# Eight-core attention and FFN kernel: order of the opening products, value-weight loading, and the last output block

**Trace summary.** How to read it: one execution, slowest core, us unless ns; L and a number is a source line. 1 busy time by engine, 2 the same in 40 slices (tenths; PEclk the granted TensorE clock), 3 DMA queues, 4 the chain that set the end, 5 groups by cost and what they waited for, 6 DMA issues and landing times.

```text
span 1447.8 us, 31390 instructions; the slowest of 8 cores (1439.5 to 1447.8 us)
## 1 busy us (share of the span) xinstructions
PE 1416.1 (98%) x12652; PEld 1055.7 (73%) x12652; DVE 755.4 (52%) x1075; ACT 355.5 (25%) x472; POOL 70.9 (5%) x134
## 2 busy tenths in 40 slices
PE   6999999999999999999999999999999999999997
PEld 3877887866666778888646888745888745888743
DVE  6887664554344233757413666513675613565713
ACT  5543432311111111323201222201232301232201
POOL 0000000000000000000002000002000002000002
PEclk9999999999999999999999999999999999999999
DMA  9467854798464047998779555779655679655544
GB/s 283 158 136 250 247 179 137 174 286 233 125 166 129 17 148 176 268 262 238 217 215 278 165 154 152 204 206 281 182 149 155 177 228 296 178 159 147 150 127 145
DMA packets 82319, 274.28 MB, mean 189 GB/s; under 512 B 9345, under 2 KB 9601, under 8 KB 78466
## 3 DMA queue, kind: packets, MB, share of 16 engines
q1 hardware_dynamic: 65810, 195.46, 45.0%
q0 software_dynamic: 14496, 73.41, 19.9%
q10 hardware_dynamic: 1872, 3.41, 0.8%
HBM read 222.43 MB, written 68.68 MB: 201 GB/s over the span
## 4 chain that ended last, share of the span: by engine, by line
PE 85%; DMA 5%; DVE 3%; issue 3%; ACT 1%; SPq 1%; POOL 1%; DVEq 0%; POOLq 0%; ACTq 0%
PE ps L521 84%; DMA sx<-x 3%; DMA wst_scr<-tb 2%; PE ps L646 1%; PE ps L529 1%; SPq L370 1%; ACT xt L1306 0%; DMA xt<-x 0%; POOL out L514 0%; POOL sx L498 0%; DVE st L865 0%; DVE st L866 0%; DVE fh L1232 0%; DVE fh L1234 0%; ACT xr L1288 0%
## 5 line engine op out<-in xcount | busy, mean ns | idle before, releaser
L521 PE MATMUL ps<-xs,ring 128*128 128x256 f16 x5376 | 588.5, 273 | 5.9 <-DVE fh L1220 2.7
L521 PEld LDWEIGHTS ps<-xs,ring 128*128 128x128 f16 x5376 | 525.5, 98 | 69.1 <-issue 7.4
L521 PE MATMUL ps<-ring,hA_hi 128*128 128x512 f16 x672 | 254.7, 379 | 0.0
L521 PE MATMUL ps<-ring,hA_lo 128*128 128x512 f16 x672 | 254.7, 379 | 0.0
L521 PE MATMUL ps<-xr,wqh 128*128 128x128 f16 x1728 | 146.9, 219 | 0.0
L521 PE MATMUL ps<-xr,wql 128*128 128x128 f16 x864 | 145.7, 219 | 0.0
L521 PEld LDWEIGHTS ps<-xr,wqh 128*128 128x128 f16 x1728 | 133.5, 98 | 2.9
L521 PEld LDWEIGHTS ps<-ring,hA_lo 128*128 128x128 f16 x672 | 65.8, 98 | 78.8
L521 PEld LDWEIGHTS ps<-ring,hA_hi 128*128 128x128 f16 x672 | 65.8, 98 | 78.8
L1288 ACT ACTIVATE hA_hi<-fh 128x1536 f16<-128x1536 f32 (+1 forms) x48 | 81.2, 1693 | 50.7 <-DVE fh L1165 50.7
L521 PE MATMUL ps<-pT_hi,v_hi 128*128 128x128 f16 x544 | 92.0, 219 | 0.0
(11 more groups left out here) (165 smaller groups left out, 1537.1 us busy)
## 6 DMA issues: line engine op xcount, KB each, us to landing
ring<-wst_scr SPq DMA_DIRECT2D x252, 512.0 KB, 4.2
xs_scr<-xr POOLq DMA_DIRECT2D x8, 1792.0 KB, 6.8
xs<-xs_scr POOLq DMA_DIRECT2D x8, 1792.0 KB, 16.7
pb<-wprep POOLq DMA_DIRECT2D x13, 1024.0 KB, 9.7
wst_scr<-tb SPq DMA_DIRECT2D x52, 256.0 KB, 6.1
wst_scr<-pb SPq DMA_DIRECT2D x39, 256.0 KB, 3.2
xt<-x SPq DMA_DIRECT2D x16, 512.0 KB, 11.0
sscr<-stl SPq DMA_DIRECT2D x16, 512.0 KB, 3.6
```

The lines of the kernel that those rows point to most:

```text
L521: return te.matmul(out, lhsT, rhs, start=start, stop=stop, skip_group_check=shared)
```

**Starting point.**

| | us |
|---|---|
| time, median of 3 runs | 1469.77 (1448.51 to 1473.18) |
| profiled execution, time | 1449.4 |
| profiled execution, span of its slowest core | 1447.8 (cores 1439.5 to 1447.8) |
| TensorE busy (PE) | 1416.1 (98%) |
| VectorE busy (DVE) | 755.4 (52%) |
| ScalarE busy (ACT) | 355.5 (25%) |
| DMA | 274.28 MB, 189 GB/s |

**Reference program.**

```python
# x: (8, 2048, 1024) f32
xn = layernorm(x)
q, k, v = split(xn @ w_qkv.T, 3)                  # 512 columns each
attn = softmax(causal(q @ k.T * 512**-0.5))
s = (attn @ v) @ w_out.T + b_out
h = silu(xn @ (w_gate/127).T) * (xn @ (w_up/127).T)   # hidden 3072, int weights
g = silu(h @ (w_down/127).T)
out = x + s * g
```

**Change tried.** The q/k blocks B11 and B21 are loaded ahead of the second pair and of the value weights, which get other staging places, so that the load of B21 no longer waits for the split of the value weights. TensorE does `plain_block(0, 0)` and `plain_block(1, 0)` right after the first transposes, then turns pair 1, and then does the four value groups of pairs 0 and 1. VectorE and ScalarE follow this order; VectorE now rounds B11 and ScalarE both value halves. In pair 2, the value tile of h = 0 is rounded and split ahead of the sums of pair 3. In the FFN, some steps of the sums of units 16 and 17 come later in their cell, the store of unit 15 one ring load earlier, `sx` has four buffers, and in the last token block the last product (pr 4) is done for its token tile j = 0 first and for j = 1 after it, with `x4` and `finish` of each tile following directly.

```diff
@@ -55,6 +55,7 @@
 NSLOT = NCELL * len(CELL_STEPS) + NCELL * len(DOWN_STEPS)
 NGRP = NSLOT // 2
 RING = 11
+NSX = 4
 QSTEPS = [1, 5, 6, 2, 7, 3, 4]
 FIRST = (B11, B21, B12, B22)
 FIRST_PR = {B11: 1, B21: 2, B12: 4, B22: 3}
@@ -128,7 +129,7 @@
     wtf = vspan[:, :, 1024:1536]
     kT = (place("kT_hi", [128, NT, KQ, 128], FP16, at=at(96)), place("kT_lo", [128, NT, KQ, 128], FP16, at=at(112)))
     vtk = (place("v_hi", [128, NT, DQ], FP16, at=at(128)), place("v_lo", [128, NT, DQ], FP16, at=at(144)))
-    wvf = place("wvf", [128, KD, DQ], F32, at=at(144))
+    wvf = [vspan[:, :, 1536:2048], vspan[:, :, 1024:1536]]
     R3 = 160
     wqh = {pr: place(f"wqh{pr}", [128, 4, 512], FP16, at=at(o))
            for pr, o in ((1, 160), (5, 164), (6, 168), (2, 172), (7, 192), (3, 196), (4, 200))}
@@ -170,7 +171,7 @@
     u_u2 = place("u_u2", [128, 512], F32, at=at(182))
     d_s1 = [place(f"d_s1{i}", [128, 512], F32, at=at(184 + 2 * i)) for i in range(2)]
     d_g = [place(f"d_g{i}", [128, 512], F32, at=at(188 + 2 * i)) for i in range(2)]
-    sx = [place(f"sx{i}", [128, 2, 512], F32, at=at(192 + 4 * i)) for i in range(2)]
+    sx = [place(f"sx{i}", [128, 2, 512], F32, at=at(192 + 4 * i)) for i in range(NSX)]
     d_u2 = [fh[:, 3], fh[:, 4]]
     d_s15 = [fh[:, 5], fh[:, 6]]
 
@@ -196,9 +197,9 @@
     UNIT_AT = {1: 6, 3: 7, 5: 8, 6: 9, 8: 10, 9: 11, 10: 12, 11: 13}
     FFN_SUMS = {(0, 8): (14, 0), (0, 9): (14, 1), (0, 10): (14, 2), (0, 11): (14, 3),
                 (1, 6): (15, 0), (1, 7): (15, 1), (1, 8): (15, 2), (1, 12): (15, 3),
-                (2, 6): (16, 0), (2, 7): (16, 1), (2, 8): (16, 2), (2, 12): (16, 3),
-                (3, 6): (17, 0), (3, 7): (17, 1), (3, 8): (17, 2), (3, 12): (17, 3)}
-    FFN_STORE = {18: 14, 25: 15, 32: 16, 39: 17}
+                (2, 8): (16, 0), (2, 9): (16, 1), (2, 12): (16, 2), (2, 13): (16, 3),
+                (3, 8): (17, 0), (3, 9): (17, 1), (3, 12): (17, 2), (3, 13): (17, 3)}
+    FFN_STORE = {18: 14, 24: 15, 32: 16, 39: 17}
     RING_A = 10
     QA, QB_, QG = 6, 5, 7
     QBANK = {1: QA, 2: QA, 6: QB_, 7: QB_, 4: QB_, 5: QG, 3: QG}
@@ -216,7 +217,7 @@
 
     names = (
         ["dC", "dC2", "dX0", "dX1", "dX2", "dX3", "dWv0", "dWv1", "dB0", "dB1", "dB2", "dB3", "dWo",
-         "dS0", "dS1", "dP0", "dP1", "dQ0", "dQ1", "dZ0", "dZ1", "dXS", "dL0", "dL1",
+         "dS0", "dS1", "dP0", "dP1", "dQ0", "dQ1", "dZ0", "dZ1", "dXS", "dL0", "dL1", "dL2", "dL3",
          "dQs0", "dQs1", "dQb0", "dQb1", "dQb2"]
         + [f"dO{i}" for i in range(8)] + [f"rg{i}" for i in range(RING)]
         + ["ve_own", "se_own", "gp_own"]
@@ -391,15 +392,15 @@
 
         x_load(0)
         sy.dma_start(out=ident, in_=ident_d.ap()).then_inc(on["dC"], 16)
+        w_load(B11)
+        w_load(B21)
+        x_load(1)
         for h in range(2):
-            sy.dma_start(out=wvf[:, 4 * h:4 * h + 4], in_=wq_r[:, 4 * h:4 * h + 4, 1024:1536]).then_inc(on[f"dWv{h}"], 16)
-        x_load(1)
-        for b in (B11, B12, B22):
-            w_load(b)
+            sy.dma_start(out=wvf[h], in_=wq_r[:, 4 * h:4 * h + 4, 1024:1536]).then_inc(on[f"dWv{h}"], 16)
+        w_load(B12)
+        w_load(B22)
         sy.dma_start(out=maskt, in_=mask_d.ap()).then_inc(on["dC2"], 16)
         sy.dma_start(out=brow, in_=brow_d.ap()).then_inc(on["dC2"], 16)
-        sy.wait_ge(on["wv_half"], 2)
-        w_load(B21)
         x_load(2)
         x_load(3)
         for z in range(NP - 1):
@@ -495,11 +496,11 @@
 
         def sx_load(n):
             ti, hb = all_blk[n]
-            gp.dma_start(out=sx[n % 2][:, 0], in_=s_q[ti, hb]).then_inc(on[f"dL{n % 2}"], 16)
-            gp.dma_start(out=sx[n % 2][:, 1], in_=x_q[ti, hb]).then_inc(on[f"dL{n % 2}"], 16)
-
-        sx_load(0)
-        sx_load(1)
+            gp.dma_start(out=sx[n % NSX][:, 0], in_=s_q[ti, hb]).then_inc(on[f"dL{n % NSX}"], 16)
+            gp.dma_start(out=sx[n % NSX][:, 1], in_=x_q[ti, hb]).then_inc(on[f"dL{n % NSX}"], 16)
+
+        for n in range(NSX):
+            sx_load(n)
         o_bufs = {2: d_g, 7: d_s15, 3: d_u2, 4: d_s1}
         for tb in range(NTB):
             if tb + 1 < NTB:
@@ -512,8 +513,8 @@
                     ti, hb = all_blk[n]
                     gp.wait_ge(on["o_add"], n + 1)
                     gp.dma_start(out=o_q[ti, hb], in_=o_bufs[pr][j]).then_inc(on[f"dO{n % 8}"], 16)
-                    if n + 2 < len(all_blk):
-                        sx_load(n + 2)
+                    if n + NSX < len(all_blk):
+                        sx_load(n + NSX)
 
 
     def tensor_program(te):
@@ -557,6 +558,8 @@
             pr = FIRST_PR[blk]
             if z == 0:
                 te.wait_ge(on["wq_lo"], n + 1)
+                te.wait_ge(on["ev_lo_e"], 1)
+                te.wait_ge(on["ev_lo_o"], 1)
             for t in range(2):
                 o = first_bank[2 * (n // 2) + t]
                 if z and n % 2 == 0:
@@ -679,14 +682,14 @@
 
         te.wait_ge(on["dC"], 16)
         turn_pair(0)
-        v_group(0, 0)
-        v_group(0, 1)
+        plain_block(0, 0)
+        plain_block(1, 0)
         turn_pair(1)
-        plain_block(0, 0)
-        v_group(1, 0)
-        v_group(1, 1)
-        for n in range(1, 4):
-            plain_block(n, 0)
+        for z in range(2):
+            for h in range(2):
+                v_group(z, h)
+        plain_block(2, 0)
+        plain_block(3, 0)
         turn_pair(2)
         for n in range(4):
             plain_block(n, 1)
@@ -821,6 +824,19 @@
                     te.wait_ge(on["s15d"], 2 * tb + 2)
                 else:
                     te.wait_ge(on["x7d"], 2 * tb + 2)
+                if tb == NTB - 1 and pr == 4:
+                    for j in range(2):
+                        for u in range(NCELL):
+                            n, s = divmod(2 * NGRP * tb + 2 * GU_GRP + NCELL * idx + u, 2)
+                            if s == 0 and j == 0:
+                                te.wait_ge(*ring_in(n))
+                            for hp in range(2):
+                                w = ring[n % RING][:, s, hp * 512:(hp + 1) * 512]
+                                for hl in range(2):
+                                    ins = mm(bank(banks[j]), hA[hl][:, lc, 2 * u + hp, j * 128:(j + 1) * 128], w,
+                                             False, u == NCELL - 1 and hp == 1 and hl == 1, shared=True)
+                        ins.then_inc(on["dn_mm"], 3)
+                    continue
                 for u in range(NCELL):
                     n, s = divmod(2 * NGRP * tb + 2 * GU_GRP + NCELL * idx + u, 2)
                     if s == 0:
@@ -851,7 +867,7 @@
         def wv_split(h):
             c = slice(4 * h, 4 * h + 4)
             ve.wait_ge(on["wv_hi"], h + 1)
-            ve.scalar_tensor_tensor(wvl[:, c], wvf[:, c], SA, wvh[:, c], ALU.mult, ALU.subtract).then_inc(on["wv_half"], 1)
+            ve.scalar_tensor_tensor(wvl[:, c], wvf[h], SA, wvh[:, c], ALU.mult, ALU.subtract).then_inc(on["wv_half"], 1)
 
         def wq_split(n, pr, src):
             ve.wait_ge(on["wq_hi"], n + 1)
@@ -984,28 +1000,28 @@
         for h in range(2):
             ln_stats(0, (h,))
             ln_factors(0, (h,))
+        ve.wait_ge(on[f"dB{B11}"], 16)
+        ve.tensor_scalar_mul(wqh[1], wstage[B11], SA).then_inc(on["wq_hi"], 1)
+        wq_split(0, 1, wstage[B11])
         evac_e(0)
-        ve.wait_ge(on["dWv0"], 16)
-        ve.tensor_scalar_mul(wvh[:, 0:4], wvf[:, 0:4], SA).then_inc(on["wv_hi"], 1)
+        evac_o(0)
+        wq_split(1, 2, wstage[B21])
+        ln_stats(1)
+        ln_factors(1)
+        sums(0)
         wv_split(0)
         wv_split(1)
-        evac_o(0)
-        ln_stats(1)
-        sums(0)
-        ln_factors(1)
-        wq_split(0, 1, wstage[B11])
-        v_lo(0, 0)
         evac_e(1)
         evac_o(1)
+        v_lo(0, 0)
+        sums_lo(0)
         v_lo(0, 1)
-        sums_lo(0)
-        wq_split(1, 2, wstage[B21])
+        wq_split(2, 4, wstage[B12])
+        wq_split(3, 3, wstage[B22])
         sums(1)
         v_lo(1, 0)
-        wq_split(2, 4, wstage[B12])
-        wq_split(3, 3, wstage[B22])
+        sums_lo(1)
         v_lo(1, 1)
-        sums_lo(1)
         ve.tensor_tensor(wtf, wstage[B12], wstage[B11], ALU.subtract).then_inc(on["wt_sum"], 1)
         ln_stats(2)
         wq_split(4, 5, wtf)
@@ -1038,10 +1054,13 @@
                 evac_o(z + 1)
             if z > 2:
                 q_lo(z - 1, 3, q_s1)
+            if z == 2:
+                v_lo(z, 0)
             if z + 1 < NP:
                 sums(z + 1)
             early_sums(z, "a")
-            v_lo(z, 0)
+            if z > 2:
+                v_lo(z, 0)
             if z + 1 < NP:
                 sums_lo(z + 1)
             q_s15_sum(z)
@@ -1228,10 +1247,10 @@
                     ve.scalar_tensor_tensor(u_s1, u_s1, SH, g_c11, ALU.mult, ALU.mult).then_inc(on["h21"], 1)
 
         def finish(buf, n):
-            ve.wait_ge(on[f"dL{n % 2}"], 32 * (n // 2 + 1))
```

(45 more changed lines are left out.)

**Predicted.** TensorE, busy 1416.1 of 1447.8 us, was taken to bound the kernel, leaving only idle time, clock and tail to win. Gains of 0.7 + 3.8 + 2.3 + 1.4 = 8.2 us took 1449.4 to about 1442 us; range 1436 to 1464.

**Effect.** The kernel now needs 1.5% more time.

The changed kernel took 1471.1 us in the median of 6 executions (1468.7 to 1564.4); the kernel before, timed beside it, took 1459.1 us (1446.0 to 1473.2). The ratio is 1.015, with a 95% interval of 1.013 to 1.017: slower by 1.5%, where 1442 us had been forecast. In every one of the 6 executions of the changed kernel at least one pair of cores ran for a while at a lower granted clock, while the ratio leaves out the executions of the kernel before that are as long: these were 3 of its 6, at 1469.8 to 1473.2 us, the others taking 1446.0 to 1448.5 us. So a long execution of the changed kernel (four of the six took 1468.7 to 1472.4 us, the others 1494.9 and 1564.4 us) is about as long as a long one of the kernel before; what differs is how often it comes.

A forecast was written before the change was run, and what follows sets the result against it.

The forecast's parts named there:

- the opening: Start of the kernel: first product at about 17.5 us, second transposes no longer wait 0.98 us; net gain about 0.7 us.
- pair 2: Second value group: moving the value tile ahead removes a 2.1 us v_lo wait and 1.7 us from half clock; 3.8 us.
- the FFN: First token block's fh waits (2.7 us, half counted) and a d_s wait (1.5 us, 1 us counted): 2.3 us together.
- the end: Last token block: first tile finished under the second tile's matmuls, so about 1.4 us go.
- the way to the other side: Opening: q weights land late, first product some 4 us later, VectorE holds second transposes and first value group; 1455 us.

The follow-up runs named there:

- the first of the two waits alone: Changed kernel with pair 2's statistics and factors moved ahead of the difference of weight blocks, leaving only the v_lo wait: 1443.1 us, ratio 0.9981.
- the second alone: Changed kernel with pair 1's value tile rounded and split ahead of the low parts of its sums: 1471.9 us, ratio 1.0183; on another chip 1447.3 us.

**Why the prediction was wrong.**

The forecast was 1442 us, from the 1449.4 us of the profiled execution before, as a sum of four gains: 0.7 us in the opening, 3.8 us in pair 2, 2.3 us in the FFN and 1.4 us at the end. They make 8.2 us, so the sum gives 1441.2 us. The measured time was 1471.1 us, 1.5% slower.

**The main cause is a lowered clock, and no term of the sum had it.** In the profiled execution TensorE of four cores ran at a granted clock of 0.81 from 63.5 to about 223 us. They ended at 1464.7 to 1468.3 us, the four cores at full clock at 1442.3 to 1443.6 us. Those 24 us are most of the 29 us between forecast and measurement: with the other four cores alone the time would have been about 1445 us, an estimate from their 1443.6 us and the 1.6 us by which the time exceeds the span. All six executions of the changed kernel had a pair of cores (0-1, 2-3, 4-5, 6-7) at such a clock; of the six executions of the kernel before, three were as long (1469.8 to 1473.2 us). The prediction took a clock of 1.00 for granted outside one stretch in pair 2. It started from an execution without the loss, although two of the three times before were 1469.8 and 1473.2 us, and its range ended at 1464 us, below both.

**The step that failed is the opening.** It was forecast to start its first product at about 17.5 us, to let the second transposes follow without a wait, and to win 0.7 us. Call a pair of cores lowered when its mean clock is under 0.99. With the opening alone put into the kernel before, the kernel took 1473.0 us and 13 of 24 pairs were lowered, in 5 of 6 executions. With all of the change but the opening it took 1440.2 us, 5.5 us faster than before, and 2 of 24 pairs were lowered, in 1 of 6 executions. The kernel before had 10 of 68 pairs, in 7 of 17, all on the same chip. So the lowered clock came more often with the opening. It isn't the order of the products: with that order kept, and only the value tile of pair 1 and the statistics of pair 2 moved ahead of the low parts of the sums of pair 1, 2 of 24 pairs were lowered on that chip, in 1 of 6 executions, and the kernel took 1441.3 us, ratio 0.9967. Counted in executions each of these samples is small.

**What the forecast of the opening missed in time.** The first product started at 18.52 us on core 4, not 17.5, as VectorE could begin to round the first weight block, B11, only at 12.35 us; on four cores the clock was 0.50 from the wait ahead of that product until 22 to 24 us. The second transposes indeed no longer waited. But two waits came in their stead: 1.56 us at 57 us for v_lo, behind 1.91 us of rounding and 2.29 us of low parts of the sums, and 1.7 to 2.2 us ahead of the third transposes, as VectorE got to the statistics of pair 2 later. On two of the four cores without the lowered clock it was 0.50 for some 3 us behind that. The prediction had named VectorE, busy 22 of 25 us, as the way to the other side, but had not followed its order one op at a time past the second transposes. TensorE of core 6 was idle for 18.1 of the first 100 us with the change, and for 14.6 us where the value tile and the statistics were moved ahead and both waits were gone. Even then the opening won nothing: 1441.3 us with it against 1440.2 us without it on one chip, a loss of 1.1 us where 0.7 us of gain was forecast. With its waits the undisturbed cores ended at 1442.3 to 1443.6 us, while with all but the opening they ended at 1436.6 to 1438.1 us: about 5 us, though two runs of different jobs are compared.

**The other terms.** The end gave 1.4 us as forecast (3.1 us instead of 4.5 us from the last sum to the last addition). In pair 2 the wait of 2.1 us and the half clock behind it went, as forecast; but 1.0 to 1.5 us came back as a new wait for q_s a few us later, which the forecast didn't have. The half clock was there before on six of the eight cores; cores 4 and 7 had kept 1.00 behind the same wait. In the FFN half of the waits for fh and 1 us of the wait for d_s were forecast to go; with all but the opening none of either was left. But they had been 2.7 and 1.5 us only on core 1, the slowest core of that execution: on the other seven the waits for fh made 0 to 2.2 us, and there was none for d_s. With the whole change 0.3 to 1.1 us for fh was left on three of the four cores at full clock. The three parts other than the opening were forecast at 7.5 us together and gave 5.5 us, against executions of the kernel before of 1444.8 to 1447.1 us; the 1449.4 us that the forecast started from is longer than all of these.

**What stays open.** What in the new opening lowers the clock wasn't settled. A wait of 1.65 us put into the kernel before left it at 6 of 48 pairs. With the first of the two waits alone 0 of 48 pairs were lowered, with the second alone (4.5 us) 20 of 20, both on one chip; there only the order of the work of VectorE and ScalarE, and with it TensorE's waits, differed, so on that chip the program decides. But the same kernel with the second wait alone gave 3 of 52 on another chip. On a third chip a single wait of 3.7 us, with the value tile and the statistics early, gave 4 of 44, none of them with the loss of 24 us, while the first wait and one of 3.1 us gave that loss in 6 of 12 executions. In the changed kernel the fall at 63.5 us comes ahead of the second wait, so that wait can't have caused it in the same core. The kernel with the first wait alone has the same work of TensorE up to there and another order of VectorE and ScalarE; that the summed load of the engines decides is an idea that no run here tests. The Trainium skill ("TensorE: Matmul & The Clock Gate", Part 1) names a peak-current limiter at 13/16 for such a clock; that it was this limiter is argued from the ratio 0.81 alone.

**What to carry to other kernels.**

When a reordering leaves TensorE's work the same, follow the engines that feed it op by op past the point of the change: a low part that nobody waits for (here 2.29 us of sums) must not stand ahead of one that frees a bank. Read spans and clock by core before any other view; a loss of 24 us that only some cores have, at a mean clock of 0.975, is not in the waits, and a stretch view of a hit and an untouched core shows it in two rows. Look at all times of the kernel before and not only at the profiled one: here two of three were already 20 us longer, and the wait that made 2.7 us on the slowest core was 0 to 2.2 us on the others. Put the parts of a change on the chip singly, beside the kernel before on the same chip: here one part was worth 5.5 us, and the other lost 24 us in 5 of 6 executions, where the kernel before lost as much or more in 7 of 17. Then take a second chip: a kernel that was lowered in every pair on one chip was hardly so on the next.

**What the runs showed of the hardware.**

- A third level of the granted clock, 0.81, beside 1.00 and 0.50. It came in pairs of cores (0-1, 2-3, 4-5, 6-7). In the three traces that have it, it lasted some 160 us (63 to 223, 62 to 223 and 79 to 241 us) and cost some 24 us. A few executions took far longer, up to 1724.6 us, also of the kernel before (1723.6 us); their mean clock of 0.81 to 0.82 over the whole span says that it held nearly throughout.
- It depends on the chip as well as on the program: 20 of 20 pairs and 3 of 52 for the same kernel on two chips, 20 of 20 and 0 of 48 for two kernels on one chip.
- After a wait of 1.56 us the clock stayed at 1.00. After waits of 2.1 to 3.1 us it was 0.50 on some cores and stayed at 1.00 on others: on six of eight after 2.1 us, two of four after 2.2 us, four of eight after 3.1 us. With waits of 3.7 and 4.5 us it fell to 0.50 on all eight cores, on six and on seven of them before the wait had ended, and stayed there for 3 to 7 us.
- The recorded clock didn't always match the pace of the matmuls: from 19 to 23 us of the profiled execution TensorE of cores 5 and 7 started 11 to 13 matmuls per us at a recorded clock of 1.00, as many as cores 0, 2 and 4 at 0.50, and 22 per us from 24 us on.
